# Two selection products of a transformer layer moved to other places in TensorE's order

## The diff under test

In the first attention (`a` = 0) the first queries' selection moves ahead of the keys' projection, and the second queries' selection moves from ahead of the maxima to behind two of them; the third maximum moves behind the transposes of the first negated maxima. The two streams' evictions of the first queries and of the keys are shared between VectorE and ScalarE. GpSimd's first additions wait for the second negated maxima. Before the last attention the keys' selection (`ks`, 2, 0) moves behind the 8-bit product (`ffn8`). Five counts of fillers change, and two are removed (that of `vproj` had no reader in TensorE's program).

```diff
--- before.py
+++ after.py
@@ -110,7 +110,7 @@
 def attention_phases(a):
 
     ctx = ATT[a]["ctx"]
-    stack = {0: [("q", a), ("ctx",), ("k", a), ("qs", a, 0), ("ks", a, 0), ("qs", a, 1)],
+    stack = {0: [("q", a), ("ctx",), ("qs", a, 0), ("k", a), ("ks", a, 0)],
              1: [("k", a), ("q", a), ("ks", a, 0), ("qs", a, 0), ("ks", a, 1), ("mx", a, 0), ("mx", a, 1), ("qs", a, 1)],
              2: [("q", a), ("qs", a, 0), ("qs", a, 1)]}[a]
     values = [("vproj", a)] if a < 2 else []
@@ -126,8 +126,9 @@
 
 
     if ctx:
-        scores = maxima(0, 1) + [("negmax", a, 0)] + values + maxima(2) + [("mt", a, 0)] + maxima(3)
-        scores += [("negmax", a, 1)] + ex(0, 0, 1) + [("mt", a, 1)] + ([("b_split",)] if a == 2 else []) + ex(1, 0, 1) + pv(0, 0, 1)
+        scores = maxima(0, 1) + [("negmax", a, 0)]
+        scores += [("qs", a, 1)] + values + [("mt", a, 0)] + maxima(2) if a == 0 else maxima(2) + [("mt", a, 0)]
+        scores += maxima(3) + [("negmax", a, 1)] + ex(0, 0, 1) + [("mt", a, 1)] + ([("b_split",)] if a == 2 else []) + ex(1, 0, 1) + pv(0, 0, 1)
         scores += [("o_t", a, 0)] + pv(1, 0, 1) + [("ot", a, 0)]
     else:
         scores = maxima(2, 3) + [("negmax", a, 0)] + values + maxima(4) + [("mt", a, 0)] + maxima(5)
@@ -148,7 +149,7 @@
     + attention_phases(1)
     + layernorm(2) + [("z_t", 2), ("ffn1", 0), ("mask_setup",), ("ffn1", 1), ("w8_setup", 1), ("ffn2",)]
     + layernorm(3) + [("k", 2), ("vproj", 2), ("x_add",), ("ex_hi", 0)]
-    + [("stats", 4), ("aggr", 4), ("rstd", 4), ("k_lo",), ("ks", 2, 0), ("norm", 4), ("z_fp8",), ("ffn8",), ("ex_hi", 1)]
+    + [("stats", 4), ("aggr", 4), ("rstd", 4), ("k_lo",), ("norm", 4), ("z_fp8",), ("ffn8",), ("ks", 2, 0), ("ex_hi", 1)]
     + layernorm(5) + [("z_t", 5)]
     + attention_phases(2)
     + layernorm(6) + [("z_t", 6), ("x_copy",), ("router",), ("route",), ("expert", 0), ("w_stack",), ("expert", 1), ("w_t",), ("expert", 2),
@@ -167,7 +168,9 @@
     if name == "mt":
         return ["dve"] if ph[2] else ["act"]
     if name == "qs":
-        return ["dve"] if ph[1:] in ((0, 0), (2, 1)) or ph[1:] == (1, 0) and s == 0 else ["act"]
+        return ["dve"] if ph[1:] == (2, 1) or ph[1:] in ((0, 0), (1, 0)) and s == 0 else ["act"]
+    if ph == ("ks", 0, 0):
+        return ["dve"] if s == 1 else ["act"]
     if name == "ex":
         return ["act"]
     return {
@@ -223,11 +226,11 @@
 
 
 KEEP_UP = {
-    ('z_t', 0): (24, 0), ('q', 0): (4, 0), ('mx', 0, 0): (0, 1), ('mt', 0, 0): (2, 0), ('mt', 0, 1): (3, 0),
+    ('z_t', 0): (24, 0), ('q', 0): (4, 0), ('mt', 0, 0): (2, 0), ('mt', 0, 1): (3, 0),
     ('ot', 0, 1): (2, 0),
     ('ao_t', 0): (4, 0), ('z_t', 1): (13, 0), ('k', 1): (8, 0), 
     ('ot', 1, 1): (4, 0), ('ao_t', 1): (5, 0), ('z_t', 2): (13, 0), ('ffn1', 0): (7, 0),
-    ('k', 2): (1, 0), ('x_add',): (5, 5), ('vproj', 2): (2, 0), ('z_fp8',): (3, 0), ('ffn8',): (11, 0), ('z_t', 5): (28, 0), ('q', 2): (5, 0),
+    ('k', 2): (1, 0), ('x_add',): (6, 8), ('z_fp8',): (1, 0), ('ffn8',): (8, 0), ('z_t', 5): (17, 0), ('q', 2): (5, 0),
     ('mt', 2, 0): (2, 0), ('mt', 2, 1): (3, 0), ('ot', 2, 0): (1, 0),
     ('ot', 2, 1): (3, 0), ('ao_t', 2): (5, 0), ('z_t', 6): (13, 0), ('router',): (1, 0),
 }
@@ -527,6 +530,9 @@
                         if s == 0:
                             eng.wait_ge(row_in, 16)
 
+                            for t in STREAMS:
+                                eng.wait_ge(sems["negmax_ready"][t], 2)
+
                             g.tensor_tensor(row[:, R_E1, :], row[:, R_E1, :], row[:, R_SOB, :], ALU.add).then_inc(rows_ready, 1)
                             g.tensor_tensor(row[:, R_E2, :], row[:, R_E2, :], row[:, R_FOB, :], ALU.add).then_inc(rows_ready, 1)
 
@@ -627,6 +633,8 @@
                         a_.activation(Vx[a][s][0:np_, 0:kt, :, 0:HD], b[0:np_, 0:kt * P].rearrange("p (t h d) -> p t h d", t=kt, d=HD), ACT.Copy).then_inc(c.counted("act_read", s), 1)
                 elif name == "ks":
                     for s in STREAMS:
+                        if jobs_of(ph, s) != ["act"]:
+                            continue
                         if c.news("bank_full", s, JOB_OF[ph] + 1):
                             eng.wait_ge(sems["bank_full"][s], JOB_OF[ph] + 1)
                         b = bank[s][(JOB_OF[ph]) % RING]
@@ -876,6 +884,12 @@
                             ins = v.scalar_tensor_tensor(q_lo[s][:, i, 0:wide], b[:, at:at + wide], col[:, bias + s:bias + s + 1],
                                                          q_hi[s][:, i, 0:wide].bitcast(F32), ALU.add, ALU.subtract)
                             ins.then_inc(c.counted("dve_read" if i == projected(ph)[-1][0] else "dve_step", s), 1)
+                elif ph == ("ks", 0, 0):
+                    s = 1
+                    if c.news("bank_full", s, JOB_OF[ph] + 1):
+                        eng.wait_ge(sems["bank_full"][s], JOB_OF[ph] + 1)
+                    b = bank[s][JOB_OF[ph] % RING]
+                    v.tensor_copy(Ks[0][s][:, :, 0:NKP], b[:, 0:NHP * NKP].rearrange("p (h k) -> p h k", h=NHP)).then_inc(c.counted("dve_read", s), 1)
                 elif name == "qs" and jobs_of(ph, 0) == ["dve"]:
                     for s in STREAMS:
                         if jobs_of(ph, s) != ["dve"]:
@@ -1226,7 +1240,7 @@
 
                     for s in STREAMS:
                         eng.wait_ge(sems["x_summed"][s], 1)
-                        keep_up(s, ph, free(s, ("ks", 2, 0)))
+                        keep_up(s, ph, free(s, ("z_fp8",)))
                 elif name in ("ks", "qs"):
                     a, key = ph[1], name == "ks"
                     wide = NKP if key and ATT[a]["ctx"] else S
```

## The program it belongs to

```python
x = x + L0_xattn(layernorm(x), ctx, mask0)      # cross attention, self attention, FFN of 1024 (gelu), each + residual and layernorm
x = x + L0_ffn(layernorm(x))                    # both operands rounded to 8 bits, product in fp16
x = x + L1_xattn(layernorm(x), ctx, ctx, mask1) # cross attention with a boolean mask
x = x + L1_ffn(layernorm(x))                    # 8 experts, the 2 best of each token

def mha(x, ctx, mask):                          # the core of each attention
    q, k, v = (split_heads(z @ w + b) for z, w, b in ((x, qw, qb), (ctx, kw, kb), (ctx, vw, vb)))
    scores = einsum("bhqd,bhkd->bhqk", q, k) / 4 + mask
    return merge_heads(einsum("bhqk,bhkd->bqhd", softmax(scores), v))
```

## Where the time went without the edit

| what | before |
| --- | --- |
| median time | 138.57 us |
| lowest time | 138.28 us |
| the profiled execution's own time | 138.35 us |
| its span, slowest core | 136.6 us |
| spans of all cores | 135.8 to 136.6 us |
| PE (TensorE) busy | 126.1 us, 92% |
| weight loads (PEld) busy | 104.8 us, 77% |
| DVE (VectorE) busy | 88.0 us, 64% |
| ACT (ScalarE) busy | 61.7 us, 45% |
| POOL (GpSimd) busy | 44.9 us, 33% |
| filler matmuls (L1146) | 176, 29.5 us busy |
| chain that ended last | PE 60%, DVE 25%, issue 4% |

### Profiler output for the unedited kernel

The page is one execution under the profiler, slowest core; times in us unless marked ns, Lnnn a source line. Parts: engine busy times, 40 slices in busy tenths (PEclk is TensorE's granted clock), DMA queues, the critical chain, the costliest instruction groups (busy, mean ns, idle before and its releaser), DMA issues.

```text
span 136.6 us, 2695 instructions; the slowest of 8 cores (135.8 to 136.6 us)
## 1 busy us (share of the span) xinstructions
PE 126.1 (92%) x1014; PEld 104.8 (77%) x1014; DVE 88.0 (64%) x287; ACT 61.7 (45%) x138; POOL 44.9 (33%) x67
## 2 busy tenths in 40 slices
PE   6787999999999889999999997999999999999990
PEld 6777987487897756758799996997787658888680
DVE  2526295257356997943776999653287475769873
ACT  4224536759367259765227708482502662040100
POOL 8600560005999500000650002606000999340000
PEclk9999999999999999999999999999999999999999
DMA  3989999830000099000000000000000000000002
GB/s 90 187 221 326 323 352 297 271 129 0 0 0 0 5 302 301 19 0 0 0 0 5 0 0 0 2 5 2 0 0 5 0 0 0 0 5 0 0 2 77
DMA packets 3921, 9.99 MB, mean 73 GB/s; under 512 B 1247, under 2 KB 2244, under 8 KB 3268
## 3 DMA queue, kind: packets, MB, share of 16 engines
q1 hardware_dynamic: 3764, 9.80, 23.3%
q10 hardware_dynamic: 144, 0.02, 0.2%
HBM read 9.55 MB, written 0.26 MB: 72 GB/s over the span
## 4 chain that ended last, share of the span: by engine, by line
PE 60%; DVE 25%; issue 4%; ACT 3%; POOL 3%; DMA 3%; DVEq 0%; POOLq 0%
PE ring L1156 11%; PE ring L1146 8%; PE obank L1167 5%; PE ring L1255 4%; DVE mxv L904 4%; PE ring L1250 4%; PE ring L1313 4%; PE ring L1283 3%; DVE stats L786 3%; DMA X<-in_x 3%; PE ring L1321 3%; PE ring L1195 2%; PE ring L1344 2%; DVE X L1114 2%; PE ring L1367 2%
## 5 line engine op out<-in xcount | busy, mean ns | idle before, releaser
L1146 PE MATMUL ring<-busy 128*128 128x256 f32 x176 | 29.5, 311 | 1.9 <-POOL busy L481 1.1
L1146 PEld LDWEIGHTS ring<-busy 128*128 128x128 f32 x176 | 24.8, 206 | 3.6 <-issue 1.2
L662 ACT ACTIVATE probs<-ring 77x512 f32<-77x512 f32 (+1 forms) x32 | 16.9, 595 | 6.6 <-PE ring L1321 6.3
L506 POOL TENSOR_TENSOR rstd<-ve,half_neg 128x1 f32<-128x1 f32 x6 | 3.3, 555 | 34.6 <-DVE ve L793 34.6
L521 POOL TENSOR_TENSOR w_lo<-w,w_hi 128x512 fp32r<-128x512 f32 x8 | 10.2, 1310 | 10.7 <-DVE mpad L922 10.7
L904 DVE TENSOR_REDUCE mxv<-ring 128x2 f32<-128x512 f32 x16 | 9.9, 685 | 1.7 <-PE ring L1286 1.7
L617 ACT ACTIVATE q_hi<-ring,col 128x256 fp32r<-128x256 f32 (+1 forms) x12 | 5.1, 425 | 12.0 <-PE ring L1156 11.7
L876 DVE SCALAR_TENSOR_TENSOR q_lo<-ring,col,q_hi 128x256 fp32r<-128x256 f32 (+1 forms) x12 | 5.1, 422 | 8.0 <-ACT q_hi L617 7.7
L550 POOL TENSOR_TENSOR w_lo<-w,w_hi 128x512 fp32r<-128x512 f32 x8 | 9.9, 1277 | 0.0
L901 DVE TENSOR_REDUCE mxv<-ring 128x4 f32<-128x308 f32 x16 | 6.8, 473 | 4.2 <-PE ring L1283 4.1
L508 POOL TENSOR_TENSOR rstd<-ve,half_neg 128x2 f32<-128x2 f32 x4 | 2.9, 713 | 19.8 <-DVE ve L801 19.8
(11 more groups left out here) (209 smaller groups left out, 286.5 us busy)
## 6 DMA issues: line engine op xcount, KB each, us to landing
w<-in_weights SPq DMA_DIRECT2D x4, 1024.0 KB, 11.9
w<-in_weights SPq DMA_DIRECT2D x6, 256.0 KB, 9.2
w<-in_weights SPq DMA_DIRECT2D x2, 768.0 KB, 12.2
row<-in_rows SPq DMA_DIRECT2D x1, 1408.0 KB, 10.8
X<-in_x SPq DMA_DIRECT2D x1, 256.0 KB, 3.7
w_raw<-in_w_t SPq DMA_DIRECT2D x1, 256.0 KB
out<-X SPq DMA_DIRECT2D x2, 128.0 KB, 1.7
ctx_raw<-in_ctx SPq DMA_DIRECT2D x1, 77.0 KB
```

The costliest lines, as they stand in the source:

```text
L662: a_.activation(probs[s][0:np_, 2 * (gb % 2) + row_half(s, ph[3]), :], b[0:np_, :], ACT.Exp, scale=QSCALE).then_inc(c.counted("act_read", ...
L1146: mm(b[:, 0:2 * P], busy[:, 0:P], busy[:, :], start=True, stop=True)
```

## A guess before measuring

The prediction took TensorE's program order to bound both places, with unneeded work ahead of the chain's next step. Gains of 0.5 us in the first attention and 0.5 us in the 8-bit stage took 138.57 to about 137.5 us, range 136.7 to 138.6.

## Timing with the edit

New time over old: 1.0203, so slower.

The changed kernel took 141.19 us (median of four runs, 141.02 to 141.80), the kernel before 138.47 us beside it. The ratio is 1.0203, with a 95% interval from 1.0188 to 1.0217: 2.0% slower, 2.7 us. Ratios leave out runs that took over 1.5% more than the fastest of the same kernel or in which one die was over 1% longer at a lower clock, here one of before at 403.42 us and one of after at 141.80 us. The profiled execution took 141.19 us, at a span of 139.4 us; before it was 138.35 and 136.6. The spans of before lay within 0.8 us of each other; now they reach from 136.5 to 139.4.

A forecast was written before the change was run, and what follows sets the result against it.

The forecast's parts named there:

- stands at work that the next step on the chain doesn't need: First attention and 8-bit stage: TensorE, running in program order, does work there that delays the chain; moving it gains time.
- The maxima start 1.0 us earlier, since the keys come out 0.4 us earlier: First attention: keys out at about 15.5 us, so the first maxima, before at 16.50 us, gain about 1.0 us.
- The first attention yields 0.5 us: First attention: of the maxima's 1.0 us about 0.5 us survives, as the third maximum waits and two reductions must end.
- not near 21.2 as forecast: First attention: two reductions of 0.86 us each, back to back, end near 21.2 us in place of 21.75.
- The 8-bit stage yields 0.5 us: 8-bit stage: transposes start 0.8 us earlier; selection and 17 fillers behind the product lose 0.3 us; 0.5 us is left.
- GpSimd's later additions cost nothing: GpSimd's row additions, now later, were priced at nothing, since their readers come well after.
- The rival: keys' eviction slips by 1.2 us, 139.3 us: First attention: context keys' eviction slips 1.2 us behind the queries' one, additions delay the exponentials: 139.3 us; no separate chance.

## Afterwards

### Why the prediction was wrong

The main cause of the measured outcome: the change leaves TensorE without work in two waits of the first attention (0.4 us ahead of the keys' selection, 0.7 us ahead of the first maxima), and in four runs the granted clock fell on 29 of 32 cores; where a trace was kept, on seven of eight cores, it fell from 1.00 to 0.50 in or shortly behind the second wait. That costs 3.1 us on a core that falls: the first attention took 26.15 us on such a core and 23.01 us on the one that kept its clock, in the same execution. With eight filler matmuls put into the two waits, and nothing else altered, the kernel took 138.27 us in place of 141.19, the time of before (138.31 beside it).

Point by point:

- *TensorE "stands at work that the next step on the chain doesn't need", so taking that work away brings the maxima forward at no cost.* This step failed. The second queries' selection was not needed by the maxima, but it was what TensorE did while the keys were copied out. Before, TensorE was busy in all 4.50 us from 12.0 to 16.5 us; after, in 3.39, and the clock fell. The prediction counted the waits as time and left out what they do to the clock, for which no term, no rival and nearly no chance (0.02 for slower by over 2%) was kept. That the kernel carried 176 fillers for 29.5 us was in the profile, as a sign that idle time of TensorE might matter in it.
- *The maxima start 1.0 us earlier, since the keys come out 0.4 us earlier.* Mis-sized. With the clock kept they started at 16.23 us, 0.3 us earlier, and the keys were out at 16.08 us, 0.2 us later than before. The first queries' selection, put ahead of the keys, waits for their second part; ScalarE then copies these queries for 0.69 us, and only behind that rounds the context's mask, for which the keys' selection waits 0.44 us, until 13.31 us.
- *The first attention yields 0.5 us.* Wrong in sign even at full clock: it lost 0.5 us (23.01 against 22.47 us). The third maximum now stands behind the second selection, the values' projection, two fillers and the transposes, one after another on TensorE, so VectorE idled 1.69 us and reduced four maxima from 20.62 us on, where the kernel before had done two of them by 20.43. They ended at 22.25 us, not near 21.2 as forecast.
- *The 8-bit stage yields 0.5 us: transposes 0.8 us earlier, 0.3 us given back.* The mechanism was right and the size nearly so. In the changed kernel it won 0.6 us; alone, without the rest of the change, 0.9 us (137.41 against 138.31 us), as GpSimd's power for the next layernorm then started 0.34 us sooner.
- *GpSimd's later additions cost nothing.* In the first attention the trace bears that out: on the core that kept its clock the chain of waits from 8.40 to 31.41 us holds no step of GpSimd. But those 0.34 us appear in every traced core of the kernels with the first attention's part of the change and in none without; whether the waits added to GpSimd's program cause them is open.
- *The rival: keys' eviction slips by 1.2 us, 139.3 us.* The eviction slipped by 0.2 us only; the time ended on that side by way of the clock.

The sum by the measured terms, for a core that falls: 0.5 for the order, less 0.6 at the 8-bit stage, plus 3.1 for the clock, 3.0 us on the two stages; the time went up by 2.7. At full clock the whole change is worth about nothing, as the kernel with both waits filled shows (138.27 against 138.31 us): the 0.9 us that the 8-bit stage wins alone are lost again to the first attention's part.

### What to carry to other kernels

Work that is off the chain may be holding TensorE's clock, as the second selection did here (29 of 32 cores fell without it, 8 of 80 with it put back): before moving it out of a wait, look at what the engine will do in its place, and put fillers or other work there in the same change. Read the granted clock core by core and not as a mean: a single core that falls sets the time of all eight. Where some cores of one execution keep the clock and others lose it, their two traces separate the cost of the order from that of the clock without a further run.

### What was not expected of the hardware

- Short waits were enough. With two gaps of 0.4 and 0.7 us, and all of TensorE's other time from 12.0 to 16.5 us busy, the clock fell on 29 of 32 cores, and 0.50 was then granted for several microseconds of unbroken work (16.5 to 23.3 us on core 0). Yet the kernel before has a gap of 0.77 us at about 11 us on each core and kept 1.00 behind it, so the length of one gap does not tell; what does, no run here separates.
- Whether a core falls differs from core to core and from run to run for the same program: with only the first wait left open (about 4.1 us busy of that stretch) it was 3 of 32 cores with fillers in the second wait and 8 of 80 with the second selection there, and other cores from run to run. These two kernels, with medians of 140.82 and 140.13 us, thus hold runs of 138.1 to 138.4 us as well.
